# A decoder layer on one core: another order in the attention batches, and a routing chain with fewer and narrower steps

### What is the reference?

```python
x = x + L0_attn(layernorm(x))                       # Mamba
x = x + L0_xattn(layernorm(x), ctx_1024, ctx_1024)  # 16 heads of 32
x = x + L0_ffn(layernorm(x))                        # 8 experts, top 2, capacity
...
scores = jnp.einsum('bhqd,bhkd->bhqk', qh, kh) / jnp.sqrt(jnp.asarray(DK, qh.dtype))
probs = jax.nn.softmax(scores, axis=-1)
ctx = jnp.einsum('bhqk,bhkd->bhqd', probs, vh)
return concat @ Wo.T + bo
...
cap = int(math.ceil(CF * N / E))
probs = jax.nn.softmax(x @ Wr + br, axis=-1)
gates, ids = jax.lax.top_k(probs, K)
order = jnp.lexsort((-flat_g, flat_ids))
...
rank = jnp.arange(M) - starts[s_ids]
valid = rank < cap
```

### What was edited?

In a batch of the attention stage, the score tile (1, 1) is issued ahead of the first tile of the output projection. That tile now goes to bank `psQ` and waits for the low part of each context block by itself, inside its loop; the second tile stays in `psV`. Key tile 4 then waits for the first residual addition, which reads `psQ`, and VectorE does that addition behind the row maximum (1, 1). On the queue of transfers, the store of the finished rows and the load of the next context move behind key tile stores. ScalarE evicts key tile 6 ahead of the copy of the turned rows.

In routing, the count products take `float32r` operands in place of `float32`. The threshold is spread by one transpose in place of two half words and a product with ones. The places are worked out for expert 0 alone ahead of its list; those of the other seven follow behind it, and TensorE's part of that goes between the filler products.

```diff
@@ -1051,6 +1051,9 @@
             return psV if first(b) and t else psQ
+        def o_bank(t):
+            return psV if t else psQ
         def tile(b, i):
...
@@ -1124,12 +1127,9 @@
                     store(qs_d, tq_st, 0, range(2, KD))
                     load(qs_d, tq_st, q_ld, qst[par], (0, 1, 0), 64, slice(0, H))
-                if prev2:
-                    sp.wait_ge(x2_s, 2 * (b - 1))
-                    sp.dma_start(y_v[b - 2], xres[:]).then_inc(x2_st, 16)
+                if second(b):
+                    next_context(b)
                 if cur:
-                    if not last(b) and not first(b):
-                        next_context(b)
                     for n in range(2):
...
@@ -1137,6 +1137,11 @@
                         store(ks_d, tk_st, KD, range(2 * n, 2 * n + 2))
                         load(ks_d, tk_st, k_ld[n], kst[par], (0, 0, 1), 32 * n + 32, slice(n * (H // 2), (n + 1) * (H // 2)))
+                        if prev2 and n == 0:
+                            sp.wait_ge(x2_s, 2 * (b - 1))
+                            sp.dma_start(y_v[b - 2], xres[:]).then_inc(x2_st, 16)
+                    if not last(b) and not first(b) and not second(b):
+                        next_context(b)
                 if prev2:
...
@@ -1326,6 +1331,8 @@
                     if i == KD:
                         pe.wait_ge(cx_lo, KD * b + KD)
+                        if prev2:
+                            pe.wait_ge(x2_s, 2 * (b - 2) + 1)
                     n = i // KD
...
@@ -1417,12 +1424,17 @@
                         pe.wait_ge(w_lo, 8)
                     if t:
-                        pe.wait_ge(x2_s, 2 * (b - 2) + 1)
+                        pe.wait_ge(cf_s, 2 * KD * (b - 1))
+                    elif cur:
+                        pe.wait_ge(qk_f, U * b + KD)
                     else:
-                        pe.wait_ge(co_lo, KD * (b - 1))
+                        pe.wait_ge(v_cp, 2 * B)
+                        wait(pe, x2_s, 2 * (b - 2))
                     c = slice(t * P, t * P + P)
                     for kk in range(KD):
-                        mm = split_mm(psV[:], co_h[:, kk, c], co_l[:, kk, c], w_h[3][:, kk, :], w_l[3][:, kk, :],
+                        if not t:
+                            pe.wait_ge(co_lo, KD * (b - 2) + kk + 1)
+                        mm = split_mm(o_bank(t)[:], co_h[:, kk, c], co_l[:, kk, c], w_h[3][:, kk, :], w_l[3][:, kk, :],
                                       kk == 0, kk == KD - 1)
...
@@ -1471,10 +1483,11 @@
                 if prev:
                     turned(0, 0)
+                if prev:
+                    scores(1, 1)
                 if prev2:
                     out_proj(0)
                 if prev:
-                    scores(1, 1)
                     turned(0, 1)
...
@@ -1764,11 +1777,11 @@
                     ctx_hi(b - 1, 0)
                     exps(1, 1)
+                if cur:
+                    q_f(6)
                 if prev2:
                     act.wait_ge(r_tp, b - 1)
                     copy(xn3T, psT[:], r_cp)
-                if cur:
-                    q_f(6)
                 if prev:
...
@@ -1902,7 +1915,7 @@
                     dve.wait_ge(o_mm, 2 * (b - 2) + t + 1)
                     dve.wait_ge(xb_s, 2 * (b - 1))
-                    dve.tensor_tensor(xres[:, t, :], psV[:], xres[:, t, :], ALU.add).then_inc(x2_s, 1)
+                    dve.tensor_tensor(xres[:, t, :], o_bank(t)[:], xres[:, t, :], ALU.add).then_inc(x2_s, 1)
...
@@ -1917,10 +1930,10 @@
                 if prev2:
                     ctx_lo(b - 2, KD - 1)
-                    x2(0)
                 if prev:
                     row_max(1, 1)
                 if prev2:
+                    x2(0)
                     x2(1)
...
@@ -2168,30 +2181,33 @@
+        both0, upto0 = rb("both0", [P, 2, T], BF16), rb("upto0", [P, 2, T], BF16)
-        thr, hi_i, lo_i = (rb(n, [P, NE], I32) for n in ("thr", "hi_i", "lo_i"))
+        thr = rb("thr", [P, NE])
+        groups, groups_r = rb("groups", [P, P]), rb("groups_r", [P, P], F32R)
+        counts, counts_a = rb("counts", [P, NC], F32R), rb("counts_a", [P, NC], F32R)
+        psR = psH[1][:, 0:P]
+        psA0 = psH[0][:, 0:2 * T].rearrange("p (a t) -> p a t", a=2)
...
@@ -2360,25 +2377,33 @@
                 if (t + 1) % (TH // 2) == 0:
                     mm.then_inc(gt_mm, 1)
+            pe.wait_ge(made, MADE + 1)
             for rd in range(ROUNDS):
                 pe.wait_ge(cn_s, rd + 1)
                 if rd == ROUNDS - 1:
-                    pe.matmul(psD, groups[:], counts[:], start=True, stop=True).then_inc(gr_mm, 1)
+                    pe.matmul(psD, groups_r[:], counts[:], start=True, stop=True).then_inc(gr_mm, 1)
                     continue
-                pe.matmul(psD, groups[:], counts[:], start=True, stop=False)
+                pe.matmul(psD, groups_r[:], counts[:], start=True, stop=False)
                 pe.wait_ge(sign_s, 3 * rd + 4)
-                pe.matmul(psD, groups[:], counts_a[:], start=False, stop=True).then_inc(gr_mm, 1)
+                pe.matmul(psD, groups_r[:], counts_a[:], start=False, stop=True).then_inc(gr_mm, 1)
             pe.wait_ge(th_s, 1)
-            pe.matmul(psC, ones[:], digits[:].rearrange("p a e -> p (a e)"), start=True, stop=True).then_inc(th_mm, 1)
-            pe.wait_ge(made, MADE + 4)
+            pe.transpose(psR, th1[:].bitcast(F32).broadcast_to([P, P]), ident[:]).then_inc(th_mm, 1)
+            pe.wait_ge(made, MADE + 5)
             pe.wait_ge(pre_s, 2)
-            pe.matmul(psA, below_b[:], both[:], start=True, stop=False)
-            pe.matmul(psA, ones_b[:], upto[:], start=False, stop=True)
-            pe.matmul(psC[:, 0:NE], ones_b[:], upto[:, 0, :, T - 1], start=True, stop=True).then_inc(mm_s, 1)
+            pe.matmul(psA0, below_b[:], both0[:], start=True, stop=False)
+            pe.matmul(psA0, ones_b[:], upto0[:], start=False, stop=True)
+            pe.matmul(psC[:, 0:1], ones_b[:], upto0[:, 0, T - 1:T], start=True, stop=True).then_inc(mm_s, 1)
+            def place_rest():
+                pe.wait_ge(pre_s, 4)
+                pe.matmul(psA, below_b[:], both[:], start=True, stop=False)
+                pe.matmul(psA, ones_b[:], upto[:], start=False, stop=True)
+                pe.matmul(psC[:, 0:NE], ones_b[:], upto[:, 0, :, T - 1], start=True, stop=True).then_inc(mm_s, 1)
...
@@ -2412,7 +2437,9 @@
             FIRST = -(-HALF // R)
             make_list(0)
-            busy(36)
+            busy(12)
+            place_rest()
+            busy(24)
             for t in range(NT - 1):
...
@@ -2651,37 +2678,49 @@
                     dve.tensor_tensor(cand1[:], base[:], dig[:], ALU.bitwise_or).then_inc(cand_s, 1)
                     dve.wait_ge(cand_s, rd + 2)
-            for i, (op, by) in enumerate(((ALU.logical_shift_right, 16), (ALU.bitwise_and, 0xffff))):
-                did(dve.tensor_scalar(part_i[:], th1[:], by, None, op))
-                did(dve.tensor_copy(part_f[:], part_i[:]))
-                did(dve.tensor_scalar(digits[:, i, :], first_of[:], part_f[:, 0:1], None, ALU.mult))
             dve.sem_inc(th_s, 1)
             dve.wait_ge(th_mm, 1)
-            did(dve.tensor_copy(hi_i[:], psC[:, 0:NE]))
-            did(dve.tensor_copy(lo_i[:], psC[:, NE:]))
-            did(dve.tensor_scalar(hi_i[:], hi_i[:], 16, None, ALU.logical_shift_left))
-            did(dve.tensor_tensor(thr[:], hi_i[:], lo_i[:], ALU.bitwise_or))
-            th = over_t(thr[:].bitcast(F32))
-            dve.tensor_tensor(both[:, 0], gate[:], th, ALU.is_gt).then_inc(pre_s, 1)
-            did(dve.tensor_tensor(both[:, 1], gate[:], th, ALU.is_equal))
+            thr_e = psR.rearrange("p (e g) -> p e g", g=GRP)[:, :, 0]
+            did(dve.tensor_copy(thr[:], thr_e))
+            dve.tensor_scalar(both0[:, 0], gate[:, 0, :], thr[:, 0:1], None, ALU.is_gt).then_inc(pre_s, 1)
+            did(dve.tensor_scalar(both0[:, 1], gate[:, 0, :], thr[:, 0:1], None, ALU.is_equal))
             dve.wait_ge(pre_s, 1)
-            dve.wait_ge(made, MADE + 4)
-            dve.tensor_tensor_scan(upto[:].rearrange("p a e t -> p (a e t)"), within[:].rearrange("p a e t -> p (a e t)"),
-                                   both[:].rearrange("p a e t -> p (a e t)"), 0.0, ALU.mult, ALU.add).then_inc(pre_s, 1)
+            dve.wait_ge(made, MADE + 5)
+            dve.tensor_tensor_scan(upto0[:].rearrange("p a t -> p (a t)"), within[:, 0, 0:2, :].rearrange("p a t -> p (a t)"),
+                                   both0[:].rearrange("p a t -> p (a t)"), 0.0, ALU.mult, ALU.add).then_inc(pre_s, 1)
             dve.wait_ge(mm_s, 1)
-            did(dve.tensor_copy(cnt[:], psC[:, 0:NE]))
-            did(dve.scalar_tensor_tensor(out=u[:], in0=psA[:, 0], scalar=-FAR, in1=both[:, 0], op0=ALU.add, op1=ALU.mult))
-            did(dve.tensor_tensor(v_[:], psA[:, 1], over_t(cnt[:]), ALU.add))
```

(52 more changed lines are left out.)

### What does the profiler show before the change?

How to read it: one execution, slowest core, us unless ns; L and a number is a source line. 1 busy time by engine, 2 the same in 40 slices (tenths; PEclk the granted TensorE clock), 3 DMA queues, 4 the chain that set the end, 5 groups by cost and what they waited for, 6 DMA issues and landing times. The chain is left out here.

```text
span 2543.8 us, 48007 instructions
## 1 busy us (share of the span) xinstructions
PE 2405.9 (95%) x16982; PEld 2125.6 (84%) x16983; DVE 1493.3 (59%) x2591; ACT 1213.7 (48%) x1949; POOL 655.1 (26%) x1045
## 2 busy tenths in 40 slices
PE   6999999999997899999999993799999999999998
PEld 5999999999996688888888873588888888888887
DVE  6877888888884566666666666533343343333432
ACT  6655655665652444444444443234444343434342
POOL 3211211211114444445354421203030221303031
PEclk9999999999999999999999995799999999999999
DMA  4111111111115665666656542324152433424230
GB/s 133 41 40 41 49 39 49 41 39 52 38 39 171 174 188 174 182 185 169 195 154 188 165 112 95 95 82 111 67 144 69 110 91 120 105 74 111 79 95 21
DMA packets 237795, 262.28 MB, mean 103 GB/s; under 512 B 71258, under 2 KB 161370, under 8 KB 237521
## 3 DMA queue, kind: packets, MB, share of 16 engines
q1 hardware_dynamic: 196400, 237.48, 31.4%
q0 software_dynamic: 41120, 21.67, 4.6%
HBM read 183.73 MB, written 68.80 MB: 99 GB/s over the span
## 5 line engine op out<-in xcount | busy, mean ns | idle before, releaser
L2687 DVE TENSOR_TENSOR d_h_l<-d_hf,d_h_h 128x616 fp32r<-128x616 f32 x124 | 99.2, 800 | 389.5 <-ACT d_h_h L2484 389.5
L2384 PE MATMUL d_psH<-d_xgT_h,d_w_l 128*128 128x308 f32 x1024 | 314.7, 307 | 3.5 <-ACT d_hf L2536 2.1
L2536 ACT ACTIVATE d_hf<-d_psH,d_b1c 128x308 f32<-128x308 f32 x256 | 130.9, 518 | 385.8 <-PE d_psH L2386 384.9
L2385 PE MATMUL d_psH<-d_xgT_l,d_w_h 128*128 128x308 f32 x1024 | 311.5, 304 | 0.0
L2386 PE MATMUL d_psH<-d_xgT_h,d_w_h 128*128 128x308 f32 x1024 | 311.3, 304 | 0.0
L439 PE MATMUL a_psP<-s_xnT_h,s_w_l 128*128 128x256 f32 x1024 | 297.4, 290 | 7.2 <-ACT a_zs L691 2.7
L440 PE MATMUL a_psP<-s_xnT_l,s_w_h 128*128 128x256 f32 x1024 | 290.7, 284 | 0.0
L441 PE MATMUL a_psP<-s_xnT_h,s_w_h 128*128 128x256 f32 x1024 | 290.3, 283 | 0.0
L2346 POOL DMA_INDIRECT out_dram<-d_ob,d_to x35 | 91.7, 2620 | 596.9 <-ACT d_ob L2553 588.4
L2384 PE MATMUL d_psO<-d_w_h,d_h_l 128*123 128x512 f32 x620 | 244.2, 394 | 0.0
L2385 PE MATMUL d_psO<-d_w_l,d_h_h 128*123 128x512 f32 x620 | 244.0, 394 | 0.0
(11 more groups left out here) (450 smaller groups left out, 6145.4 us busy)
## 6 DMA issues: line engine op xcount, KB each, us to landing
d_w<-in_W_dram SPq DMA_DIRECT2D x64, 1024.0 KB, 6.4
b_qst<-qs_d SPq DMA_DIRECT2D x48, 512.0 KB, 6.5
b_kst<-ks_d SPq DMA_DIRECT2D x96, 256.0 KB, 4.0
s_raw<-in_x_dram SPq DMA_DIRECT2D x16, 512.0 KB, 3.6
s_xres<-in_x_dram SPq DMA_DIRECT2D x16, 512.0 KB, 3.6
x_d<-s_xres SPq DMA_DIRECT2D x16, 512.0 KB, 2.8
s_raw<-in_ctxT_dram SPq DMA_DIRECT2D x16, 512.0 KB, 9.4
b_xa<-x_d SPq DMA_DIRECT2D x16, 512.0 KB, 7.4
```

The source lines that it names most:

```text
L2384: pe.matmul(out, lo_w, hi_x, start=first, stop=False)
L2385: pe.matmul(out, hi_w, lo_x, start=False, stop=False)
L2536: act.activation(hf[:, m % 2, n * HALF:(n + 1) * HALF], psH[n][:, 0:HALF], ACT.Silu, bias=b1c[par][:, m:m + 1]).then_inc(silu_s, 1)
L2687: dve.tensor_tensor(out, a, b_, ALU.subtract).then_inc(done, 1)
```

### How long did it take before?

| what | value |
|---|---|
| time, median of 3 runs | 2545.57 us (2544.77 to 2547.0) |
| the profiled execution, its own time | 2546.36 us |
| span of its profile | 2543.8 us |
| busy share of TensorE / VectorE / ScalarE / GpSimd | 95% / 59% / 48% / 26% |
| mean granted TensorE clock, whole span | 0.977 |
| attention stretch, 870 to 1510 us: TensorE busy, clock | 624.59 of 640 us, 1.00 |
| routing stretch, 1510 to 1625 us: TensorE busy, VectorE busy, clock | 55.45 and 72.47 of 115 us, 0.65 |

### What was expected?

The prediction took TensorE to bound attention and a serial chain to bound routing. Gains of 11 us in attention and 8 in routing, 19 together, gave 2526.5 us, range 2520 to 2534.

### Did it help?

Faster: a run takes 1.2% less time than it did.

| what | before | after |
|---|---|---|
| time, median | 2545.17 us (2542.55 to 2547.0, 4 runs) | 2514.34 us (2511.15 to 2518.82, 4 runs) |
| ratio, 95% interval | | 0.9881 (0.9863 to 0.9899) |
| span of the profile | 2543.8 us | 2513.4 us |

The change takes off 30.8 us. The prediction was 2526.5 us, 2520 to 2534: the direction was right, the size too small, and the time lies under the range.

What follows compares the result with a forecast made beforehand.

Steps and rivals of the forecast that it cites:

- 11 of the 11.8 us back: Attention, before the output projection's first tile: TensorE's wait for the last context block, 11.8 us in 14 batches, shrinks by 11.
- The score tile fills the wait and the projection begins on the blocks that are there: Attention: about 0.5 us of score work and starting on three ready blocks delay the last block's need by some 2 us.
- The moved transfers answer to nothing that TensorE waits for now: Attention, transfer queue: moving the rows' store and context load closes no present TensorE wait; no gain was counted.
- Routing, 8 us: Routing, a serial chain: cuts in count rounds, threshold and places, less at most 0.5 us given back, save 8 us.
- the end of the tenth round: Routing's search rounds: one-pass count products save 0.4 us in nine rounds and 0.2 in the tenth, 3.8 us.
- the threshold: Routing, from the threshold's first split to the comparison: a transpose and a copy take 1.2 of 2.8 us, saving 1.6.
- the places: Routing, from comparison to first list's start: fewer columns cut 6.5 us to 3.4, saving 3.1.
- The moved part: Routing: the other seven experts' 6.6 us moves behind the first list into VectorE's 6.3 us idle; at most 0.5 shows.
- The way to the other side, a late context load: Attention: context reaches GpSimd late, TensorE waits 2 us in each of 14 batches, costing 28 us, 2554 us; rated low.

### Why was the prediction too small?

The change took 30.8 us off, 2545.17 to 2514.34; the forecast was 19, of them 11 in attention and 8 in routing. **The main cause is in attention.** TensorE lost some 1.5 us in each of 14 batches, at two places: 1.2 us around the output projection and 0.3 us on average at key tile 7. The new orders of products and of transfers together close both: a middle batch fell from 44.46 to 43.02 us. From the first row maximum of the third batch (871.5 us before, 871.3 after) to the first step of routing (1540.8 and 1519.1) that is 21.5 us: 17.0 at the projection, 4.0 at key tile 7. With the routing part of the change alone the kernel took 2534.91 us, 20.6 more than with all of it; its stretch of attention, unchanged, was 2.7 us longer than that of the kernel before, so the 21.5 is good to some 3 us.

- *"11 of the 11.8 us back"*: this term was mis-sized, at 11 for 17.0 us. It took the idle time that the trace put down to the context block (0.82 us in a batch) for the whole loss there. Start to start, 0.98 us was lost in front of the projection, and 0.26 more behind that, most of it in its two tiles: 1.24 us in all. The profile sets the ends of pipelined products by a model, and part of a stall passes as busy: the same products were 8.9 us less busy in the stretch after the change. The Trainium skill, Perfetto Trace Analysis, section Optimization Strategy, has the reader "find the gaps between slices" on the engine to be made faster; in this profile the gaps alone count too little.
- *The score tile fills the wait and the projection begins on the blocks that are there*: right, and both are needed. With the first tile made to wait for all four blocks again, 0.59 us a batch came back and the kernel took 2522.91 us.
- *"The moved transfers answer to nothing that TensorE waits for now"*: this step failed; it put at nothing a term that measured 4.0 us and on which the other 17.0 hang. Key tile 6 is written where key tile 4 was, so its eviction by ScalarE waits for tile 4's stores to land, and key tile 7 waits for the eviction. TensorE's list of waits in the kernel before had 1.2 us of this, in 4 batches; the rest showed no idle time. With the transfers moved and nothing else changed, the loss at key tile 7 is gone in all 14 batches, a middle batch takes 44.24 us and the kernel 2538.19 us, 7 less than before.
- *What else the moved transfers hold*: products that start 1.24 us sooner reach key tile 7 before the stores have landed. With the old order of transfers under the new order of products the kernel took 2547.63 us, the whole gain gone. The stores landed as late as in the kernel before (tile 6 was evicted 12.5 us after the query loads' issue, 12.4 before, 9.6 with the new order), but TensorE came earlier, and lost 22.9 us at tile 7 and 6.2 at the product behind it. The 6.2 us come with the eviction's new place ahead of the copy on ScalarE, which lets the copy and the maxima wait for the stores too: the kernel before, with the copy first, loses nothing at that product. Old transfers under new products with the copy first were not run.
- *How much is queued ahead*: with the context's load (512 KB) alone put back the eviction came 11.2 us after the query loads' issue and the kernel took 2525.68 us. The Trainium skill, DMA: Bandwidth & Descriptors, section Queues, rings and completion order, says that each DMA engine consumes a ring's descriptors in order; the steps of 1.6 and 1.4 us for each 512 KB ahead fit that.
- *The eviction of key tile 6 ahead of the copy* was not in the sum. With it put back a batch stayed at 43.02 us, so it gains nothing while the stores land early; where they landed late, the product behind tile 7 lost 0.47 us a batch.
- *Routing, 8 us*: the mechanism was right, the sum a little short, at 8 for 10.4 us from the first step to the first expert product. To the first list it saved 9.5 us (60.47 to 50.97 us from the first step): 4.1 up to the end of the tenth round (forecast 3.8), 2.0 for the threshold (1.6), 3.4 for the places (3.1). The moved part gave 0.5 back at the first gathered rows, as said, and the first expert product then came 1.4 us closer behind those rows (4.64 for 6.05 us), which no run explains.
- *The way to the other side, a late context load*: it did not happen; TensorE's list of waits shows none for it.

### What carries over to other kernels?

Size a stall of TensorE from start to start against the pace of the same products elsewhere, not by its idle time. When one engine's order is made tighter, look for what was just in time: here the stores of a buffer to be written again came 0.3 us a batch too late, and the gain stood or fell with what was queued ahead of them. A wait that another engine shows (ScalarE for a store) can be the bound of the engine that shows little, but its total is no measure of that: ScalarE's wait for these stores was 8.1 us where it cost TensorE 4.0, and 24.6 us where it cost nothing. Look at how soon the bounding engine starts once that wait has ended.

### What did the runs show of the hardware?

- In this profile TensorE's busy time can hold stalls: 8.9 us less of it for the same products over the attention stretch, at a granted clock of 1.00 in both kernels (the full 2.4 GHz).
- On one queue, 512 KB issued ahead moved the landing of later stores by 1.4 to 1.6 us, so that 1 MB in front of two 128 KB stores, put back under the new order of products, made the kernel some 33 us slower over 14 batches.
- A `float32` count product shows as two instructions, a `float32r` one as one: two such products start 0.25 in place of 0.44 us apart.
